# P times V in fp32 instead of three bf16 products, in an attention and low-rank FFN layer on 8 cores

**Profile.** The page is one execution under the profiler, slowest core; times in us unless marked ns, Lnnn a source line. Parts: engine busy times, 40 slices in busy tenths (PEclk is TensorE's granted clock), DMA queues, the critical chain, the costliest instruction groups (busy, mean ns, idle before and its releaser), DMA issues.

```text
span 2741.0 us, 41148 instructions; the slowest of 8 cores (2719.2 to 2741.0 us)
## 1 busy us (share of the span) xinstructions
PE 2372.4 (87%) x15080; PEld 1011.6 (37%) x15080; DVE 1905.6 (70%) x1629; ACT 1045.3 (38%) x1294; POOL 646.3 (24%) x260
## 2 busy tenths in 40 slices
PE   4899999989888888899999998678787878999996
PEld 1344443333333333344443333223333333434432
DVE  3336598798979898765786998699899853243343
ACT  2334445454544444332543444344343222222221
POOL 0000101133324443200100433253464311010111
PEclk9899999999999999999999999899899889999998
DMA  7664553453342130333533322333131153010111
GB/s 202 195 223 127 192 181 115 155 161 110 102 131 100 63 112 28 108 119 98 177 106 111 118 74 78 108 119 101 62 89 51 43 158 96 1 62 16 47 62 47
DMA packets 214756, 291.15 MB, mean 106 GB/s; under 512 B 108448, under 2 KB 154656, under 8 KB 211488
## 3 DMA queue, kind: packets, MB, share of 16 engines
q1 hardware_dynamic: 214560, 288.52, 33.1%
HBM read 196.21 MB, written 92.27 MB: 105 GB/s over the span
## 4 chain that ended last, share of the span: by engine, by line
PE 47%; DVE 21%; issue 14%; DMA 7%; ACT 6%; POOL 4%; SPq 1%; DVEq 0%; ACTq 0%; POOLq 0%
DVE arB L1186 7%; PE O L876 7%; PE F L738 6%; PE S L852 6%; PE F L739 5%; PE F L740 5%; DVE wsum L1176 4%; PE O L738 4%; PE O L740 3%; PE O L739 3%; ACT arB L1063 3%; PE S L738 3%; PE S L740 3%; PE S L739 3%; DVE tot L1176 2%
## 5 line engine op out<-in xcount | busy, mean ns | idle before, releaser
L1063 ACT ACTIVATE arB<-S,mneg 128x1024 f32<-128x1024 f32 (+6 forms) x640 | 587.7, 967 | 744.4 <-PE S L852 330.9
L1186 DVE TENSOR_TENSOR arB<-arB 128x2048 bf16<-128x2048 f32 x192 | 568.5, 2970 | 119.9 <-ACT arB L1063 119.6
L876 PE MATMUL O<-arB 128*64 128x512 bf16 (+7 forms) x3840 | 439.1, 364 | 134.9 <-DVE arB L1186 97.1
L738 PE MATMUL F<-arA 128*128 128x512 bf16 x1080 | 422.9, 392 | 83.5 <-DVE arA L1090 34.5
L852 PE MATMUL S<-arB 64*128 64x512 bf16 (+7 forms) x3840 | 425.5, 353 | 34.8 <-ACT arB L1063 24.4
L739 PE MATMUL F<-arA 128*128 128x512 bf16 x1080 | 420.4, 389 | 0.0
L740 PE MATMUL F<-arA 128*128 128x512 bf16 x1080 | 419.8, 389 | 0.0
L1332 POOL TENSOR_TENSOR tot<-tot,arB 128x1024 f32<-128x1024 f32 x96 | 357.6, 3725 | 163.0 <-ACT arB L1063 156.1
L876 PEld LDWEIGHTS O<-arB 128*64 128x64 bf16 x3840 | 198.5, 111 | 375.9 <-issue 286.3
L1307 POOL TENSOR_TENSOR t<-t,s 128x512 f32<-128x512 f32 x32 | 74.1, 2315 | 882.3 <-DVE s L1097 882.3
L852 PEld LDWEIGHTS S<-arB 64*128 64x128 bf16 x3840 | 153.1, 97 | 286.8 <-issue 186.1
(11 more groups left out here) (111 smaller groups left out, 2468.8 us busy)
## 6 DMA issues: line engine op xcount, KB each, us to landing
arB<-ks_scr SPq DMA_DIRECT2D x80, 512.0 KB, 4.8
arB<-vs_scr SPq DMA_DIRECT2D x80, 512.0 KB, 6.0
xs_scr<-arA SPq DMA_DIRECT2D x12, 2048.0 KB, 13.2
arA<-xs_scr SPq DMA_DIRECT2D x12, 2048.0 KB, 8.2
stg<-x_fullT SPq DMA_DIRECT2D x32, 512.0 KB, 5.4
ks_scr<-arA SPq DMA_DIRECT2D x64, 256.0 KB, 2.8
vs_scr<-arA SPq DMA_DIRECT2D x64, 256.0 KB, 3.2
stg<-qkv_wT SPq DMA_DIRECT2D x24, 512.0 KB, 5.7
```

The lines of the kernel that those rows point to most:

```text
L738: e.matmul(out, lh, rh, start=start, stop=False)
L876: last = e.matmul(self.O[0][64 * h:64 * h + 64, q0:512], vt[:, a, 64 * h:64 * h + 64], b[:, h, q0:512], start=(cc == 0 and a == 0 and b is ...
L1063: e.activation(out=self.p32[G % 2][:, par, :, q0:512], in_=self.S[par][:, :, q0:512], func=AF.Exp, bias=self.mneg[:, u:u + 1], scale=0.125 ...
L1186: e.tensor_tensor(self.plf[b], self.p32f[b], self.phf[b], ALU.subtract).then_inc(s["v_pl"], 1)
```

**Timings so far.**

| | before |
|---|---|
| time, median of 3 runs | 2749.51 us (2740.11 to 2828.05) |
| profiled execution, its time | 2742.57 us |
| profiled execution, its span | 2741.0 us (cores 2719.2 to 2741.0) |
| TensorE busy | 2372.4 us (87%) |
| TensorE weight loads | 1011.6 us (37%) |
| VectorE busy | 1905.6 us (70%) |
| ScalarE busy | 1045.3 us (38%) |
| GpSimd busy | 646.3 us (24%) |
| chain that ended last | TensorE 47%, VectorE 21%, issue 14%, DMA 7%, ScalarE 6%, GpSimd 4% |
| granted TensorE clock, mean, slowest core | 0.948 of full speed |

**Task.**

```python
x = layernorm(x + attention(x))          # x: 4 x 4096 x 1024, fp32
x = layernorm(x + ffn(x))
# attention: q, k, v = x @ Wqkv.T + b; 16 heads of 64
att = softmax(where(causal, q @ k.T / 8, -inf))
out = (att @ v) @ Wo.T + bo
# ffn: gelu(((x @ U1) @ V1) + b1) @ U2 @ V2 + b2, rank 256, width 4096
```

**Change tried.** P·V takes `p32` and a V stored in fp32 as they are, in one fp32 matmul for each head and block instead of three bf16 ones. The low halves of P and of V are no longer computed; the eviction of V is a single ScalarE copy, which also frees the PSUM bank. All key sums are on VectorE, and so is the division by the sum (`t32 * s32`), which GpSimd did. The bytes of V in memory stay the same (two bf16 halves before, one fp32 now).

```diff
@@ class WorkOrder @@
-            elif self.pooled(u, i):
-                m += 1 if i == 1 else 2
...
-    def pooled(self, u, i):
-        return i % 2 == 1 and i < 4 * self.units[u][1] - 1
+    def wide(self, i):
+        return True
+
+    def wide_tile(self, key):
+        return key[0] == "v" and self.wide(key[4] // 2)
...
+        if k == "ev" and self.wide_tile(item[1]):
+            self.after(1, "st", *item[1:])
@@ memory @@
-        self.vs = scr("vs_scr", [8, 4, 128, 2, 8, 128])
+        self.vs = scr("vs_scr", [8, 4, 128, 8, 128], F32)
...
+        self.o32 = [cut(A, 80 + 2 * i, 2).bitcast(F32) for i in range(OST)]
...
+        self.v32 = [cut(Bb, 8 * i + 4, 4).bitcast(F32).rearrange("p (t d) -> p t d", t=8) for i in range(KV_SLOTS)]
@@ pe_pv @@
-        e.wait_ge(s["v_pl"], self.pl_no[G])
+        if w.wide(i):
+            e.wait_ge(s["a_exp"], 2 * G + 2)
...
+            if w.wide(i):
+                vt, p = self.v32[slot % KV_SLOTS][:, cc % 8], self.p32[G % 2][:, par]
+                for h in range(2):
+                    last = e.matmul(self.O[0][64 * h:64 * h + 64, q0:512], vt[:, 64 * h:64 * h + 64],
+                                    p[:, h, q0:512], start=(cc == 0), stop=(cc == 8 * g + 7))
+                continue
@@ act_ev @@
+        if w.wide_tile(key):
+            e.activation(out=self.o32[k % OST], in_=bank, func=AF.Copy, bias=0.0, scale=1.0).then_inc(s["a_ev"], 1)
+            return
@@ dve: n3 @@
+                e.wait_ge(s["a_oc"], k + 1)
+                e.wait_ge(s["v_bank"], self.gno[k])
+                e.tensor_tensor(self.t32, self.t32, self.s32, ALU.mult).then_inc(s["v_t32"], 1)
@@ dve_s @@
-            if i > 0 and not w.pooled(u, i):
-                if i == 2:
+            if i > 0:
+                e.wait_ge(s["a_exp"], 2 * G + 2)
+                if i == 1:
                     e.wait_ge(s["a_w"], self.aw_no[u])
                 ws = self.wsum.rearrange("p s h q -> p (s h q)")
                 self.add(e, ws, ws, self.p32f[b])
             if i == 4 * g - 1:
-                e.wait_ge(s["g_sum"], w.psums[G])
-                self.add(e, tot, tot, self.wsum[:, 0])
-                self.add(e, tot, tot, self.wsum[:, 1])
+                if u >= 2:
+                    e.wait_ge(s["t_bank"], self.tno[u - 2])
+                self.add(e, tot, self.wsum[:, 0], self.wsum[:, 1])
@@ pool @@
-            elif kind == "s" and w.pooled(*w.groups[k]):
-                self.pool_s(e, k)
-            elif kind == "n3":
-                e.wait_ge(s["v_bank"], self.gno[k])
-                e.wait_ge(s["a_oc"], k + 1)
-                e.tensor_tensor(self.t32, self.t32, self.s32, ALU.mult).then_inc(s["g_div"], 1)
```

More of the change, by code:

```diff
@@ L40, in __init__ @@
         self.slot0 = {u: s for s, (u, b) in reversed(list(enumerate(self.slots)))}
-        self.sums, self.psums, n, m = [], [], 0, 0
+        self.sums, n = [], 0
         for u, i in self.groups:
@@ L50, in __init__ @@
             if g > 0 and i == 4 * g - 1:
-                n += 2
+                n += 1
             self.sums.append(n)
-            self.psums.append(m)
         self.kv_next = self.q_next = 0
@@ L73, in put @@
         self.items.append(item)
-        if item[0] in ("lo", "bmx", "bd2", "n3", "res", "tl"):
+        if item[0] in ("lo", "bmx", "bd2", "n3", "res", "tl") or item[0] == "ev" and self.wide_tile(item[1]):
             self.closed.add(self.bank[item[1:]])
@@ L117, in run @@
         self.put(*item)
-        if k == "ev":
+        if k == "ev" and self.wide_tile(item[1]):
+            self.after(1, "st", *item[1:])
+        elif k == "ev":
             self.after(1, "lo", *item[1:])
@@ L475, in __init__ @@
         self.ost = [cut(A, 80 + 2 * i, 2).rearrange("p (h t) -> p h t", h=2) for i in range(OST)]
+        self.ov = [cut(A, 80 + 2 * i, 2).rearrange("p (a h d) -> p a h d", a=4, h=2) for i in range(OST)]
+        self.o32 = [cut(A, 80 + 2 * i, 2).bitcast(F32) for i in range(OST)]
         self.sq = cut(A, 88, 4).rearrange("p (i t) -> p i t", i=4)
@@ L490, in __init__ @@
         self.kt = [cut(Bb, 8 * i, 4).rearrange("p (h t) -> p h t", h=2) for i in range(KV_SLOTS)]
-        self.vt = [cut(Bb, 8 * i + 4, 4).rearrange("p (h t d) -> p h t d", h=2, t=8) for i in range(KV_SLOTS)]
+        self.vt = [cut(Bb, 8 * i + 4, 4).rearrange("p (t h d) -> p t h d", h=2, t=8) for i in range(KV_SLOTS)]
+        self.v32 = [cut(Bb, 8 * i + 4, 4).bitcast(F32).rearrange("p (t d) -> p t d", t=8) for i in range(KV_SLOTS)]
         self.qt = [cut(Bb, 48 + 2 * i, 2).rearrange("p (h t) -> p h t", h=2) for i in range(Q_SLOTS)]
@@ L510, in __init__ @@
         for name in ("c_const", "a_ls", "v_ls", "t_bank", "v_bank", "a_ev", "t_s", "a_exp", "a_w",
-                     "v_pl", "v_sum", "g_sum", "t_pv", "v_tl", "a_oc", "g_div", "a_n4", "v_n5", "v_bd", "g_bd",
+                     "v_pl", "v_sum", "t_pv", "v_tl", "a_oc", "v_t32", "a_n4", "v_n5", "v_bd", "g_bd",
                      "v_bdr", "c_xo", "g_xo", "v_ln", "g_ln", "v_x1", "a_th", "v_me", "g_me", "v_const",
@@ L540, in tables @@
         for u, i in w.groups:
-            n += 1 if i < 4 * w.units[u][1] else 2
+            n += 0 if w.wide(i) else 1 if i < 4 * w.units[u][1] else 2
             self.pl_no.append(n)
@@ L710, in sp_store @@
         k = self.w.proj_no[(key,)]
-        e.wait_ge(self.s["v_bank"], self.gno[key])
+        if key in self.gno:
+            e.wait_ge(self.s["v_bank"], self.gno[key])
+        else:
+            e.wait_ge(self.s["a_ev"], self.ev_no[key])
         o = self.ost[k % OST]
@@ L719, in sp_store @@
             t = 4 * (n - 1) + i
-            e.dma_start(out=self.vs[4 * R:4 * R + 4, j, :, :, t, :].rearrange("a p h d -> p h a d"),
-                        in_=o.rearrange("p h (a d) -> p h a d", a=4)).then_inc(sem, 16)
+            e.dma_start(out=self.vs[4 * R:4 * R + 4, j, :, t].rearrange("a p d -> p a d"),
+                        in_=self.o32[k % OST].rearrange("p (a d) -> p a d", a=4)).then_inc(sem, 16)
     def sp_kv(self, e, n):
@@ L733, in sp_kv @@
         e.dma_start(out=self.kt[n % KV_SLOTS], in_=self.ks[p, b]).then_inc(sem, 16)
-        e.dma_start(out=self.vt[n % KV_SLOTS], in_=self.vs[p, b]).then_inc(sem, 16)
+        e.dma_start(out=self.v32[n % KV_SLOTS], in_=self.vs[p, b]).then_inc(sem, 16)
     def mm3(self, e, out, lh, ll, rh, rl, start, stop):
@@ L785, in pe_give @@
         if self.bno[key] > NF:
-            e.wait_ge(self.s["v_bank"], self.gno[self.at_bank[self.bno[key] - NF]])
+            old = self.at_bank[self.bno[key] - NF]
+            if old in self.gno:
+                e.wait_ge(self.s["v_bank"], self.gno[old])
+            else:
+                e.wait_ge(self.s["a_ev"], self.ev_no[old])
     def pe_fill(self, e, key, k):
@@ L864, in pe_pv @@
         g = w.units[u][1]
-        e.wait_ge(s["v_pl"], self.pl_no[G])
+        if w.wide(i):
+            e.wait_ge(s["a_exp"], 2 * G + 2)
+        else:
+            e.wait_ge(s["v_pl"], self.pl_no[G])
         if i == 0 and u >= 1:
@@ L871, in pe_pv @@
             q0 = 64 * max(0, cc - 8 * g)
-            vt = self.vt[slot % KV_SLOTS][:, :, cc % 8]
+            if w.wide(i):
[4 more added lines that the diff above has]
+                continue
+            vt = self.vt[slot % KV_SLOTS][:, cc % 8]
             ph, pl = self.ph[G % 2][:, par], self.pl[G % 2][:, par]
@@ L876, in pe_pv @@
                     last = e.matmul(self.O[0][64 * h:64 * h + 64, q0:512], vt[:, a, 64 * h:64 * h + 64],
-                                    b[:, h, q0:512], start=(cc == 0 and a == 0 and b is ph),
-                                    stop=(cc == 8 * g + 7 and b is pl))
+                                    b[:, h, q0:512], start=(cc == 0 and a == 0 and b is ph), stop=False)
         last.then_inc(s["t_pv"], 1)
@@ L956, in act @@
                 p = w.units[k][2]
-                e.wait_ge(s["g_div"], k + 1)
+                e.wait_ge(s["v_t32"], k + 1)
                 if k >= 2:
@@ L1021, in act_ev @@
         hi = self.ost[k % OST][:, 0]
+        if w.wide_tile(key):
+            e.activation(out=self.o32[k % OST], in_=bank, func=AF.Copy, bias=0.0, scale=1.0).then_inc(s["a_ev"], 1)
+            return
         if kind == "v":
-            e.activation(out=hi, in_=bank, func=AF.Copy, bias=0.0, scale=1.0).then_inc(s["a_ev"], 1)
+            e.activation(out=self.ov[k % OST][:, :, 0], in_=bank.rearrange("p (a d) -> p a d", a=4), func=AF.Copy, bias=0.0, scale=1.0).then_inc(s["a_ev"], 1)
             return
@@ L1038, in act_exp @@
         if G >= 2:
[L1039 to L1042, removed]
+            if self.pl_no[G - 2]:
+                e.wait_ge(s["v_pl"], self.pl_no[G - 2])
+            if w.sums[G - 2]:
                 e.wait_ge(s["v_sum"], w.sums[G - 2])
@@ L1095, in dve @@
                 if k > 0:
-                    e.wait_ge(s["g_div"], k)
+                    e.wait_ge(s["v_t32"], k)
                 e.reciprocal(self.s32, self.fbank(k)).then_inc(s["v_bank"], 1)
```

(12 more changed lines are left out.)

**After the run.** Faster: a run takes 5.1% less time than it did.

The kernel is faster: the ratio of its times to those of the kernel before is 0.9487, with a 95% interval of 0.9358 to 0.9616.

What follows compares the result with a forecast made beforehand. TensorE was taken to bound the kernel, held back by VectorE in the attention stages. From the timed 2749.5 us, +146 for passes, -127 for P·V's waits and -85 for other idle gave about 2680 us, range 2610 to 2960 us.

Steps and rivals of the forecast that it cites:

- the fourth pass: In P·V on TensorE: four fp32 passes for three bf16 ones raise its busy 439.1 us to 585 us, +146 us.
- idle before P·V: On TensorE: the P·V matmuls no longer wait for the low halves of P from VectorE, -127 us.
- -85 us: On TensorE: estimated cut in its other 242 us idle, from earlier evictions and a clock broken less often.
- The fourfold cost of fp32: On TensorE: fp32 runs at four times the bf16 cost, read from eight 128-column transposes in 1.66 us, about 0.2 us each.
- a plain cost of 192 us: On VectorE: 72 key sums taken over from GpSimd at 2.66 us each, +192 us of its work.
- The strongest rival: In P·V: one half's fp32 passes hold back the other, 2.5 us a group, about 2980 us; chance about one third.

**Why the prediction was right, and where it was off.**

**What the change did.** VectorE, slowed by GpSimd, held TensorE back in the attention stages. In the kernel before, P·V waited 127 us for the low halves of P that VectorE subtracts. The change took VectorE from 1905.6 to 1242.5 us busy; P·V no longer waits for it, and TensorE is busy 93% of the span in place of 87%. With the low halves gone and all sums on VectorE, but the old number of bf16 passes, the kernel took 2516.79 us against 2741.65 us, 225 us less (223 us in the spans of the profiled executions); the fourth pass of fp32 then gives 96 us of that back (span 2517.7 to 2613.7 us). The net of the two is the measured gain: 127 us in the profiled executions, 2741.0 to 2613.7 us.

**The direction and the main mechanism were right, the closeness of the number is luck.** The forecast was 2680 us, within 2610 to 2960 us, with a chance of 0.48 for a gain of over 2%. The median of the four executions, 2672.11 us, lies so near only because it is the middle of 2615.31 and 2728.92 us. The ratio, 0.9487, rests on executions of 2608.59 and 2615.31 us, at the lower edge of the range and one of them just below it, so the gain itself was about twice the forecast 69 us.

**The sum against the trace.** The difference of the spans, -127 us, splits without a rest:

| term | forecast | measured in the two traces |
|---|---|---|
| P·V busy, fp32 passes | +146 us | +91 us (439.1 to 530.3) |
| idle before P·V | -127 us | -118 us (134.9 to 17.0) |
| all other idle time of TensorE | part of -85 us | -59 us (233.7 to 174.3) |
| busy time of TensorE's other work | part of -85 us | -41 us (1933.3 to 1892.1) |

(The last two rows are the busy total and span minus busy, each without P·V.)

**The term that was mis-sized is the fourth pass.** The prediction said that P·V would grow by a third of its whole busy time, 439.1 us. That busy time also holds what each group has only once, the way out of the array: a bf16 matmul of 512 columns takes 0.38 us though the next starts 0.22 us later. In full flow a group of two key blocks went from 1.52 us (12 bf16 matmuls) to 1.94 us (4 fp32 ones, recorded as 8), +28% and not +33%; and with the clock and the waits of the kernel after on both sides, P·V in three bf16 matmuls was busy 428.3 us and in fp32 530.3 us, +102 us, of which 96 us reached the end.

**The fourfold cost of fp32 was right, but the row it was read from does not show it.** The prediction took it from eight fp32 transposes in 1.66 us. During most of them the clock stood at the lower of its two levels, 1.2 GHz: the granted clock from 2178.1 to 2179.9 us is 0.62 of 2.4 GHz, while the bf16 row beside it, at 2100.93 us, ran at 1.00. At the full clock the same trace has

```profile
2119.15 0.66 PE L778 MATMUL O<-ident,arA 128*128 128x128 f32 x4
```

with starts 0.11 us apart, which is about 0.43 us for 512 columns: twice a bf16 pass, not four times. Read so, fp32 P·V would have been forecast at 2 passes for 3. It took four because each fp32 matmul of P·V stands in the trace as two records of that length, where a transpose stands as one. That this step gave the right factor is luck.

**The waits and the clock were estimated about right.** The prediction gave -127 us for P·V's waits and -85 us for earlier evictions and a better clock, together -212 us; the trace shows -118 and -100 us. The -85 us was worked out from no row, and it was charged to idle time alone, where 41 of the 100 us came out of busy time. The granted clock of the profiled core rose from 0.948 to 0.973 of 2.4 GHz. Part of this is seen in the matmuls that the change does not touch: those of Q·K were busy 425.5 us before and 407.2 us after.

```profile
L852 PE MATMUL S<-arB 64*128 64x512 bf16 (+7 forms) x3840 | 425.5, 353 | 34.8 <-ACT arB L1063 24.4
...
L864 PE MATMUL S<-arB 64*128 64x512 bf16 (+7 forms) x3840 | 407.2, 342 | 24.0 <-ACT arB L1085 14.8
```

In the stretch from 1750 to 2000 us of the kernel before, TensorE was busy for 192.0 of 250 us at a granted clock of 0.88, and in the 250 us ahead of it for 219.3 us at 0.97. The kernel after, which is further on in its work by then, was busy for 240.7 us at 0.99 from 1750 to 2000 us, and for 161.1 of 200 us at 0.91 after that.

**What the prediction overlooked is GpSimd's effect on VectorE.** It counted the sums that move to VectorE as a plain cost of 192 us, 72 adds at 2.66 us. They cost 131 us (wsum adds 255.5 to 386.9 us), since one takes 2303 ns when GpSimd is quiet. More than that: with sums and division moved to VectorE alone, and P·V still in three bf16 products, the kernel took 2653.45 us against 2741.65 us, 88 us faster, as the unchanged subtraction of the low half of P fell from 2970 to 2288 ns. With that kernel as the base, 120 GpSimd adds on tiles that nobody else reads or waits for brought it to 2801.65 us. So both engines working at once costs this much by itself, with nobody waiting for GpSimd's results. How much of the 88 us came from such waits is not separated: in the kernel before, the exponentials on ScalarE waited 74.3 us for GpSimd's key sums.

The Trainium skill, SBUF — State Buffer, section SBUF: two separate sides, says that a VectorE operation with two SBUF inputs and a GpSimd operation that reads SBUF share a port pair, which one of them holds for its whole instruction while the other is blocked. The trace agrees: a VectorE add that started under the first of two GpSimd adds took 3.98 us for 2.28 us, and the two GpSimd adds together 6.04 us. The quickest of these GpSimd adds took 1.89 us, so strictly one after the other the three would take 2.28 and twice 1.89, that is 6.06 us.

**The gains of the two halves do not add up, since both relieve VectorE.** Moving the sums alone gave 88 us. Fp32 with the sums left on GpSimd gave 119 us (2622.65 against 2741.65 us). Both together gave 127 us in the profiled executions, and the intervals do not separate that from the fp32 half alone (0.9562, 0.9543 to 0.9581, and 0.9487, 0.9358 to 0.9616). Each half relieves the same engine, and once VectorE is off the path, relieving it further brings no gain that these runs can tell from none. Fp32 as such is no gain: with the low half of P still subtracted, and GpSimd as before, the kernel took 2763.87 us, 22 us more than before; taking only that subtraction out of it gave 141 us.

**The strongest rival did not come true.** It had the fp32 passes of one head's columns keep the other's waiting, 2.5 us for a group and 2980 us in all. A group took 1.94 us.

Left open: how much of the gain comes from V's eviction in one step, with its PSUM bank free earlier; it was part of every fp32 kernel here and was not run by itself.

**What to carry to other kernels.**

Before splitting an fp32 product into three bf16 ones, price the splitting engine together with the matmuls: here the splits, with the key sums on GpSimd beside them, cost the path 225 us and saved 96 us of TensorE. Work given to GpSimd was not free for VectorE here, where both read SBUF; look at the mean of one unchanged VectorE operation with and without GpSimd beside it before counting it as relief. When two parts of a change relieve the same engine, measure each alone: the gains do not add, and the cheaper part may bring most.

**What the runs showed that was not expected.**

- GpSimd fp32 adds of 128x1024 that nothing depends on lengthened a kernel by 148 us (2653.45 to 2801.65 us) with 373.6 us of work of their own. GpSimd suffers as well: its key-sum add took 3725 ns beside a busy VectorE and 2473 ns once the subtractions were gone.
- Fp32 matmuls on 64 columns of the array run side by side with those on the other 64, as bf16 ones do: 4 of 512 columns in 1.94 us. The trace records each as two matmuls with a weight load each, while an fp32 transpose is recorded as one. These weight loads took 137 ns on average against 111 ns in bf16, and no wait showed for it.
